# A graph, mixer and feed-forward kernel: four buffers for edge sums, and a constant row added elsewhere

## The chip, the cores and the metric

One core of one Trainium2 chip runs the whole program, in float32. The metric is the device time of one execution in microseconds (us). The engines are named as in the profile: PE (matrix products), DVE, ACT and POOL (elementwise work; POOL also issues the indirect transfers), SP (issues the plain transfers). Each engine runs its own list of instructions in order, and the lists wait for one another through semaphores.

## What is computed

The input is x with 50000 rows of 256, 25000 weighted edges (src, dst) sorted by dst, and small weights. The reference, cut to its steps:

```python
xn = layernorm(x)
# two graph convolutions over the edges, each: out = segment_sum((h @ W)[src] * norm, dst) + b
h1 = 0.9 * gcn(xn, W1, b1) + 0.1 * xn
h2 = 0.9 * gcn(h1, W2, b2) + 0.1 * h1
# linear attention with a gate
q, k, v = split(xn @ Wqkv)
context = einsum("nd,nv->dv", softmax(k, over n), v)          # per head
mix = (q @ context) * sigmoid(gelu(xn @ Wg1 + bg1) @ Wg2 + bg2) @ Wproj + bproj
x = x + h2 + mix
# feed-forward in the log domain: sign product times exp(log-sum-exp) + bias
x = x + lns_linear(layernorm(x), ffn_weight, ffn_bias)
```

The constant row of this document is the sum of what the two graph biases and the projection's bias add to every row of x alike (b1, b2 scaled, and bproj). It is one row of 256 values, the same for all 50000 rows.

## The kernel before

The rows of x are worked in 98 tiles of 512 rows: 128 partitions times 4 rows (ROWS). The last tile overlaps the one before it. The edges are padded to two blocks of 128 for each tile. A setup stage prepares the weights; then four passes go over the 98 tiles, with a barrier between passes:

- the first pass (names g_, about 184 to 834 us of the span) normalises x, forms the products of the first layer and writes them to memory, with a transposed copy of xn;
- the **keys pass** (k_, about 838 to 1672 us) computes the keys, the running softmax sums, the edge sums of the first graph layer, and the *initial rows* of the second layer: each row of xn, scaled, that later sums are added to (k_xb, stored to agg_d);
- the **mixing pass** (m_, about 1680 to 2590 us) computes attention output, gate and projection, the edge sums of the second layer, and the sum of it all;
- the last pass (f_, about 2592 to 3237 us) is the feed-forward block.

The edge sums work alike in the keys and the mixing pass. POOL gathers two blocks of 128 source rows by an indirect transfer (k_xg, L892). ACT and DVE scale them and split them into a high and a low part for the product (L1108, L996). PE multiplies them with a 0/1 matrix that adds edges of one destination (L1057, L1058). ACT copies the sums out of PE's accumulator into the buffer `comb` (take_sums, L1132 in the keys pass, L1498 in the mixing pass). POOL adds them to the rows in memory with a pair of accumulating indirect transfers (scatters, L915 and L1254). Two pairs may touch the same row, so each pair waits, on POOL, until every pair before it has landed. `comb` is a ring of two, so take_sums of tile a waits until the pairs of all tiles up to a-2 have landed:

```python
act.wait_ge(comb_p, a.t + 1)
after(act, scattered, 32 * (a.t - 1))
a_.activation(comb[a.b][:, :, 0:D], pC[:, :, :], ACT.Copy).then_inc(comb_r, 1)
```

The order of work on each engine is written by hand as a step function for tile a; `walk` runs it for the 98 tiles (four written out, 23 turns of a loop of four, two written out). In the keys pass:

- POOL, step a: scatters(a-1), gathers(a+3), of_roots(a+3) (two small copies, L901 and L903, that hand ACT and DVE the row statistics "roots"), of_edges(a+4) (L882).
- ACT, step a: exps(a) (L1116, L1117), base(a+1) (rows 0 and 1 of the initial rows, L1090), take_sums(a) (L1132), take_exps(a) (L1126), first_parts(a+2) (L1099), first_of_messages(a+1) (L1108).
- DVE, step a: the maximum of the keys (L977 to L983), the low parts of the messages (L996) and of x (L989), add_sums(a-1) (L1005), base(a+1) (rows 2 and 3 of the initial rows, two tensor_scalar, L948), the 0/1 matrix of a+1 (L960 to L972).
- PE, step a: keys (L207), exp_sums(a-1) (L1046, needs take_exps of a-1), edge_sums(a), exp_rows(a) (L1066).
- SP: loads three tiles ahead (k_xTf L845, the destination row L848, k_xt L852) and the store of the initial rows (L862), which waits for both halves of them.

In the mixing pass PE's step is the attention product (pO), edge sums, gate (L1434, L1435), half 0 of the projection of a-1, the hidden layer of a+1, half 1 of the projection. Each half of the projection (L1412) begins with a product of a matrix of ones with c_parts, the split constant row, which puts that row under all the rows of the result. ACT's step has the gelu (L1502, L1505), the high parts (L1482), the messages (L1474), the first half of own (L1492), take_sums (L1498), the gate's activation (L1513), the second half of own, and the high part of the gated rows (L1518). The split of the constant row, and of another row e, is made in the setup by DVE (L472 to L486).

Of the kernel before, what the change touches and what calls it, by code (L numbers as in the profile page):

```python
# [100 lines left out]
def build_gps(nc, x, src, dst, edge_weight, W1, b1, W2, b2, Wqkv, Wproj, bproj, ln_g, ln_b,  # L101
# [7 lines left out]
    with ExitStack() as ctx:  # L109
# [47 lines left out]
        c_parts, e_parts = (sb(n, [P, 2, D], f32r) for n in ("c_parts", "e_parts"))  # L157
# [63 lines left out]
        with ExitStack() as s0:  # L221
# [9 lines left out]
            rows2 = [sb0(n, [P, D]) for n in ("c_row", "e_row")]  # L231
            c_row, e_row = rows2
            row_hi, row_lo = ring0("row_hi", 2, [P, D], f32r), ring0("row_lo", 2, [P, D])
# [107 lines left out]
            def _(dve):  # L341
# [129 lines left out]
                for n in range(2):  # L471
                    last = v.tensor_copy(row_hi[n][:, :], rows2[n][:, :])  # L472
                ch.link(last)
                ch.now()
                for n in range(2):
                    last = v.tensor_tensor(row_lo[n][:, :], rows2[n][:, :], row_hi[n][:, :].bitcast(f32), ALU.subtract)
                ch.link(last)
                ch.now()
                for n in range(2):
                    last = v.tensor_scalar(row_lo[n][:, :], row_lo[n][:, :], ident[:, 1:2], None, ALU.mult)  # L480
                ch.link(last)
                ch.now()
                ch.end()
                for n, parts in enumerate((c_parts, e_parts)):
                    for r in range(2):
                        v.scalar_tensor_tensor(parts[:, r, :], row_hi[n][:, :].bitcast(f32), ident[:, 0:1], row_lo[n][:, :], ALU.mult, ALU.add)  # L486
# [326 lines left out]
        with ExitStack() as s2:  # L813
# [3 lines left out]
            ACT_ROWS, DVE_ROWS = (0, 1), (2, 3)  # L817
# [9 lines left out]
            comb = ring2("comb", 2, [P, 2, HW])  # L827
# [5 lines left out]
            hi_r, lo_r, xb0_r, xb1_r, st_r = sem("k_hi_r"), sem("k_lo_r"), sem("k_xb0_r"), sem("k_xb1_r"), sem("k_st_r")  # L833
# [7 lines left out]
            def _(sp):  # L841
                def load_tile(a):
                    if a.live():
# [5 lines left out]
                        after(sp, xb0_r, a.t - 3)  # L849
                        after(sp, xb1_r, a.t - 3)  # L850
# [3 lines left out]
                def store(a):  # L854
                    if not a.live():
                        return
                    if a.fixed() and a.t == TILES - 1:

                        sp.wait_ge(tile_out[1 - a.b], 16 * (TILES // 2))
                    sp.wait_ge(xb0_r, a.t + 1)  # L860
                    sp.wait_ge(xb1_r, a.t + 1)
                    sp.dma_start(tile_rows(agg2_d, a.t), flat(xb[a.b])).then_inc(tile_out[a.b], 16)  # L862
# [12 lines left out]
            def _(pool):  # L875
# [18 lines left out]
                def of_roots(a):  # L894
                    if not a.live():
                        return
                    after(pool, xb0_r, a.t - 3)
                    after(pool, xb1_r, a.t - 3)
# [6 lines left out]
                def scatters(a):  # L905
# [7 lines left out]
                    for c in range(2):  # L913
                        where = bass.IndirectOffsetOnAxis(rowi[a.u][:, c:c + 1], 0)
                        pool.indirect_dma_start(h1_d[:, :], where, comb[a.b][:, c, :], None, compute_op=ALU.add).then_inc(scattered, 16)  # L915
# [9 lines left out]
                for b in range(2):  # L925
                    pool.memset(comb[b][:, :, :], 0.0)
# [11 lines left out]
            def _(dve):  # L938
                v = nc.vector

                def base(a):
                    if not a.live():
                        return
                    dve.wait_ge(x_in[a.u], 48 * (a.i + 1))
                    dve.wait_ge(roots_r, a.t + 1)
                    after(dve, tile_out[a.b], 16 * a.uses())
                    for r in DVE_ROWS:
                        last = v.tensor_scalar(xb[a.b][:, r, :], xt[a.u][:, r, 0:D], roots[a.u][:, ROWS + r:ROWS + r + 1],  # L948
                                               roots[a.u][:, 2 * ROWS + r:2 * ROWS + r + 1], ALU.mult, ALU.add)
                    last.then_inc(xb1_r, 1)  # L950
# [129 lines left out]
            def _(act):  # L1080
                a_ = nc.scalar

                def base(a):
                    if not a.live():
                        return
                    act.wait_ge(x_in[a.u], 48 * (a.i + 1))
                    act.wait_ge(roots_r, a.t + 1)
                    after(act, tile_out[a.b], 16 * a.uses())
                    for r in ACT_ROWS:
                        last = a_.activation(xb[a.b][:, r, :], xt[a.u][:, r, 0:D], ACT.Identity,  # L1090
                                             bias=roots[a.u][:, 2 * ROWS + r:2 * ROWS + r + 1], scale=roots[a.u][:, ROWS + r:ROWS + r + 1])
                    last.then_inc(xb0_r, 1)
# [36 lines left out]
                def take_sums(a):  # L1129
                    act.wait_ge(comb_p, a.t + 1)  # L1130
                    after(act, scattered, 32 * (a.t - 1))
                    a_.activation(comb[a.b][:, :, 0:D], pC[:, :, :], ACT.Copy).then_inc(comb_r, 1)  # L1132

                def step(a):
                    exps(a)
                    base(a.ahead(1))
# [3 lines left out]
                    first_of_messages(a.ahead(1))  # L1140

                first_parts(At(0, 0))
                first_of_messages(At(0, 0))
                base(At(0, 0))
                first_parts(At(0, 1))
                act.wait_ge(init, 1)
# [3 lines left out]
        with ExitStack() as s3:  # L1150
# [12 lines left out]
            comb = ring3("comb", 2, [P, 2, D])  # L1163
# [56 lines left out]
            def _(pool):  # L1220
# [23 lines left out]
                def scatters(a):  # L1244
# [7 lines left out]
                    for c in range(2):  # L1252
                        where = bass.IndirectOffsetOnAxis(rowi[a.u][:, c:c + 1], 0)
                        pool.indirect_dma_start(agg2_d[:, :], where, comb[a.b][:, c, :], None, compute_op=ALU.add).then_inc(scattered, 16)  # L1254
# [137 lines left out]
            def _(pe):  # L1392
# [13 lines left out]
                def projection(a, half):  # L1406
# [5 lines left out]
                    te.matmul(pZ[:, half, :], ones[:, :], c_parts[:, :, :].rearrange("p a n -> p (a n)"), start=True, stop=False)  # L1412
                    for r in (2 * half, 2 * half + 1):
                        last = product(te, halves(pZ)[:, r, :], rows_of(parts, r), whole(wproj_s), False, r % 2 == 1)
# [50 lines left out]
            def _(act):  # L1465
# [29 lines left out]
                def take_sums(a):  # L1495
                    act.wait_ge(comb_p, a.t + 1)
                    after(act, scattered, 32 * (a.t - 1))
                    a_.activation(comb[a.b][:, :, :], pC[:, :, :], ACT.Copy).then_inc(comb_r, 1)  # L1498
# [250 lines left out]
```

## Time and profile before

| | us |
|---|---|
| three runs | 3238.29, 3243.08, 3243.78 (median 3243.08) |
| the profiled execution | 3238.8 |
| its span in the trace | 3237.1 |

The profiled execution's own time is 1.7 us longer than its span, and 4.3 us under the median.

Busy time over the whole span:

```profile
PE 3049.8 (94%) x16330; PEld 2565.2 (79%) x16330; DVE 2721.3 (84%) x6957; ACT 2305.1 (71%) x4221; POOL 2243.4 (69%) x2580
```

Each engine has its busy time in us, its share of the span and its number of instructions; PEld is the load of weights into PE, which overlaps its products. The shares are means over passes with different limits, so each pass is read by itself. In rows of the timeline the two first numbers are the start and the duration in us; what stands in brackets is the idle time of the engine before the instruction and what ended it; xN at the end says that N instructions are merged. A row of waits has the engine, what it was about to do, its line, whom it waited for, the total in us, how often, and the longest. A row of windows has a stretch, its length, the busy time of each engine, the granted clock of PE, the mean busy share of the 16 DMA engines, and GB/s.

### The profile page before, as it was taken

The numbers are of one execution on the slowest core, as the hardware profiler recorded it, in microseconds if no ns is written. First come the engines' busy times: TensorE is split into PE (matmuls) and PEld (weight loads), VectorE is DVE, ScalarE is ACT, GpSimd is POOL, SyncE is SP. The second block draws the span as 40 slices with busy tenths as digits, with TensorE's granted clock in tenths as the row PEclk, the third lists the DMA queues.
The fourth block names the chain that finished last, engine by engine and source line by source line (L and its number), as shares of the span: only waits on it lengthen the run. The fifth ranks groups of instructions, "written<-read, shape, count | busy, mean of one in ns | idle before, by whom it ended". The sixth has DMA issues, their size and how long they took to land. (4 is left out here: it accounts for less than half of the span.)

```text
span 3237.1 us, 66914 instructions
## 1 busy us (share of the span) xinstructions
PE 3049.8 (94%) x16330; PEld 2565.2 (79%) x16330; DVE 2721.3 (84%) x6957; ACT 2305.1 (71%) x4221; POOL 2243.4 (69%) x2580
## 2 busy tenths in 40 slices
PE   7869999999799999999979999999999979999998
PEld 4558888888688888888868888888888867777777
DVE  8979999999587777777758888888888779999997
ACT  0047777777577777777748888888888767777776
POOL 0037677777677787787757777777777667777776
PEclk9979999999899999999989999999999989999999
DMA  1049999999799999999979999999999767777775
GB/s 55 4 170 334 325 332 325 329 332 330 259 275 265 269 273 274 272 267 270 268 198 260 276 279 276 278 279 275 281 278 279 192 246 247 247 252 246 247 247 180
DMA packets 351014, 832.63 MB, mean 257 GB/s; under 512 B 46588, under 2 KB 174653, under 8 KB 350967
## 3 DMA queue, kind: packets, MB, share of 16 engines
q1 hardware_dynamic: 269431, 727.56, 65.2%
q0 software_dynamic: 81536, 104.53, 18.1%
q8 instruction: 19, 0.31, 0.0%
q14 instruction: 28, 0.23, 0.0%
HBM read 468.45 MB, written 363.47 MB: 257 GB/s over the span
## 5 line engine op out<-in xcount | busy, mean ns | idle before, releaser
L1589 POOL TENSOR_TENSOR f_x2b<-f_x,ffnb_row 128x256 f32<-128x256 f32 x392 | 357.4, 941 | 134.5 <-issue 72.1
L1254 POOL DMA_INDIRECT agg_d<-m_comb,m_rowi x196 | 319.4, 1630 | 145.6 <-DMA agg_d<-m_comb,m_rowi 58.2
L609 POOL TENSOR_TENSOR g_roots<-g_ve,minus_half 128x8 f32<-128x8 f32 x98 | 187.3, 1912 | 327.0 <-DVE g_ve L686 327.0
L915 POOL DMA_INDIRECT h_d<-k_comb,k_rowi x196 | 314.8, 1606 | 124.5 <-ACT k_comb L1132 38.7
L1046 PE MATMUL k_pG<-k_xt,k_en 128*128 128x257 f32 x1568 | 362.9, 383 | 22.1 <-ACT k_en L1126 21.1
L1687 PE MATMUL f_pA<-wabsT,f_absx 128*128 128x256 f32 x1568 | 370.1, 379 | 0.0
L1046 PEld LDWEIGHTS k_pG<-k_xt,k_en 128*128 128x128 f32 x1568 | 291.8, 189 | 88.8 <-ACT k_en L1126 33.8
L1687 PEld LDWEIGHTS f_pA<-wabsT,f_absx 128*128 128x128 f32 x1568 | 297.3, 190 | 41.7
L207 PE MATMUL g_pPQ<-wpq_hi,g_xTh 128*128 128x512 f32 x784 | 315.6, 403 | 0.0
L207 PE MATMUL g_pPQ<-wpq_hi,g_xTl 128*128 128x512 f32 x784 | 309.2, 394 | 0.0
L207 PE MATMUL g_pPQ<-wpq_lo,g_xTh 128*128 128x512 f32 x784 | 307.1, 392 | 0.0
L892 POOL DMA_INDIRECT k_xg<-q_d,k_info x196 | 262.3, 1338 | 59.5 <-issue 47.3
L795 ACT ACTIVATE g_qs<-g_pPQ,g_dv 128x256 f32<-128x256 f32 x392 | 184.6, 471 | 123.7 <-PE g_pPQ L207 123.3
L776 ACT ACTIVATE g_xn<-g_xt,g_roots 128x255 f32<-128x255 f32 x392 | 231.7, 592 | 53.5 <-DVE g_r L700 53.1
L1237 POOL DMA_INDIRECT m_xg<-h_d,m_info x196 | 214.4, 1094 | 60.1 <-issue 60.1
L643 POOL DMA_INDIRECT g_dvd<-dinv_d,g_info x196 | 196.0, 1000 | 48.0 <-issue 44.2
L977 DVE TENSOR_REDUCE k_blkmax<-k_pK 128x2 f32<-128x1024 f32 x98 | 120.0, 1224 | 125.4 <-PE k_pK L207 125.4
L207 PE MATMUL m_pZ<-wproj_hi,m_yTh 128*128 128x256 f32 x784 | 219.6, 280 | 0.0
L207 PE MATMUL m_pZ<-wproj_hi,m_yTl 128*128 128x256 f32 x784 | 219.2, 280 | 0.0
L207 PE MATMUL m_pZ<-wproj_lo,m_yTh 128*128 128x256 f32 x784 | 219.1, 279 | 0.0
L1704 ACT ACTIVATE f_xf<-f_x,f_nmr,f_rstd 128x256 f32<-128x256 f32 x392 | 203.2, 600 | 20.5 <-DVE f_nmr L1634 20.5
L1332 DVE SCALAR_TENSOR_TENSOR m_yT<-m_gT,m_pO 128x1024 f32<-128x1024 f32 x98 | 119.6, 1220 | 108.3 <-issue 107.8
(275 smaller groups left out, 9661.9 us busy)
## 6 DMA issues: line engine op xcount, KB each, us to landing
h_d<-g_h SPq DMA_DIRECT2D x98, 528.0 KB, 4.5
m_h<-h_d SPq DMA_DIRECT2D x98, 528.0 KB, 6.1
g_xt<-in_x SPq DMA_DIRECT2D x98, 512.0 KB, 6.0
xT_d<-g_xTf SPq DMA_DIRECT2D x98, 512.0 KB, 6.6
q_d<-g_qs SPq DMA_DIRECT2D x98, 512.0 KB, 4.5
k_xTf<-xT_d SPq DMA_DIRECT2D x98, 512.0 KB
k_xt<-in_x SPq DMA_DIRECT2D x98, 512.0 KB
agg_d<-k_xb SPq DMA_DIRECT2D x98, 512.0 KB, 5.3
```

The lines of the kernel that those rows point to most:

```text
L207: last = te.matmul(result, left(k, l), right(k, r), start=start and k == 0 and n == 0, stop=stop and k == 1 and n == len(PASSES) - 1)
L609: pool.tensor_tensor(roots[a.u][:, 0:2 * ROWS], ve[a.u][:, :], minus_half[:, :], ALU.pow).then_inc(root_r, 1)
L643: pool.indirect_dma_start(dvd[a.u][:, c:c + 1], None, dinv_d[:, :], where).then_inc(dvd_in[a.b], 16)
L776: done = a_.activation(xn[a.b][:, r, 0:D - 1], xt[a.u][:, r, 0:D - 1], ACT.Identity, bias=roots[a.u][:, 2 * ROWS + r:2 * ROWS + r + 1], sc ...
L892: pool.indirect_dma_start(xg[a.u][:, c, :], None, q_d[:, :], where).then_inc(g_in[a.u], 16)
L915: pool.indirect_dma_start(h1_d[:, :], where, comb[a.b][:, c, :], None, compute_op=ALU.add).then_inc(scattered, 16)
L1046: last = te.matmul(pG[:, c, 0:D + 1], en[a.b][:, r, c * P:(c + 1) * P], xt[a.u][:, r, :], start=r == 0, stop=r == ROWS - 1)
L1237: pool.indirect_dma_start(xg[a.u][:, c, :], None, h1_d[:, :], where).then_inc(g_in[a.u], 16)
L1254: pool.indirect_dma_start(agg2_d[:, :], where, comb[a.b][:, c, :], None, compute_op=ALU.add).then_inc(scattered, 16)
L1589: last = pool.tensor_tensor(x2b[a.b][:, r, :], x2[a.u][:, r, :], ffnb_row[:, :], ALU.add)
L1687: last = te.matmul(halves(pA)[:, r, :], absx[a.b][:, k, r * P:(r + 1) * P], wabsT[:, k, :], start=False, stop=r % 2 == 1 and k == 1)
L1704: last = a_.activation(xf[a.b][:, r, :], x2[a.u][:, r, :], ACT.Identity, bias=nmr[a.u][:, r:r + 1], scale=rstd[a.u][:, r:r + 1])
```

## The change

In the keys pass and in the mixing pass `comb` becomes a ring of four, and take_sums of tile a waits for the pairs up to tile a-4.

In the keys pass ACT makes all four initial rows of a tile: rows 0 and 1 of tile a+2 at the end of step a, rows 2 and 3 of a+1 after exps. A new semaphore xs_r says that they are made (the store, POOL and the loads used two semaphores before). DVE then adds the constant row c_row to all four rows in place with one instruction, and xb_r lets the store go.

In the mixing pass the product with ones is gone, and the projection's product starts its own accumulation. In the setup only the row e is split; c_row stays as it is. The ones themselves stay, since e_parts uses them.

```diff
-        c_parts, e_parts = (sb(n, [P, 2, D], f32r) for n in ("c_parts", "e_parts"))
+        e_parts, c_row = sb("e_parts", [P, 2, D], f32r), sb("c_row", [P, D])
...
-                for n in range(2):
-                    last = v.tensor_copy(row_hi[n][:, :], rows2[n][:, :])
-                ch.link(last)
+                ch.link(v.tensor_copy(e_hi[:, :], e_row[:, :]))
...
-                for n, parts in enumerate((c_parts, e_parts)):
-                    for r in range(2):
-                        v.scalar_tensor_tensor(parts[:, r, :], row_hi[n][:, :].bitcast(f32), ident[:, 0:1], row_lo[n][:, :], ALU.mult, ALU.add)
+                for r in range(2):
+                    v.scalar_tensor_tensor(e_parts[:, r, :], e_hi[:, :].bitcast(f32), ident[:, 0:1], e_lo[:, :], ALU.mult, ALU.add)
...
-            ACT_ROWS, DVE_ROWS = (0, 1), (2, 3)
...
-            comb = ring2("comb", 2, [P, 2, HW])
+            comb = ring2("comb", 4, [P, 2, HW])
...
-                        after(sp, xb0_r, a.t - 3)
-                        after(sp, xb1_r, a.t - 3)
+                        after(sp, xs_r, a.t - 3)
                         after(sp, g_p, a.t - 3)
...
-                    sp.wait_ge(xb0_r, a.t + 1)
-                    sp.wait_ge(xb1_r, a.t + 1)
+                    sp.wait_ge(xb_r, a.t + 1)
                     sp.dma_start(tile_rows(agg2_d, a.t), flat(xb[a.b])).then_inc(tile_out[a.b], 16)
...
-                        pool.indirect_dma_start(h1_d[:, :], where, comb[a.b][:, c, :], None, compute_op=ALU.add).then_inc(scattered, 16)
+                        pool.indirect_dma_start(h1_d[:, :], where, comb[a.u][:, c, :], None, compute_op=ALU.add).then_inc(scattered, 16)
...
-                for b in range(2):
+                for b in range(4):
                     pool.memset(comb[b][:, :, :], 0.0)
...
-                    dve.wait_ge(x_in[a.u], 48 * (a.i + 1))
-                    dve.wait_ge(roots_r, a.t + 1)
-                    after(dve, tile_out[a.b], 16 * a.uses())
-                    for r in DVE_ROWS:
-                        last = v.tensor_scalar(xb[a.b][:, r, :], xt[a.u][:, r, 0:D], roots[a.u][:, ROWS + r:ROWS + r + 1],
-                                               roots[a.u][:, 2 * ROWS + r:2 * ROWS + r + 1], ALU.mult, ALU.add)
-                    last.then_inc(xb1_r, 1)
+                    dve.wait_ge(xs_r, a.t + 1)
+                    every_row = c_row[:, :].rearrange("p (a n) -> p a n", a=1).broadcast_to([P, ROWS, D])
+                    v.tensor_tensor(xb[a.b][:, :, :], xb[a.b][:, :, :], every_row, ALU.add).then_inc(xb_r, 1)
...
-                def base(a):
+                def base(a, rows):
                     if not a.live():
                         return
-                    act.wait_ge(x_in[a.u], 48 * (a.i + 1))
-                    act.wait_ge(roots_r, a.t + 1)
-                    after(act, tile_out[a.b], 16 * a.uses())
-                    for r in ACT_ROWS:
+                    if 0 in rows:
+                        act.wait_ge(x_in[a.u], 48 * (a.i + 1))
+                        act.wait_ge(roots_r, a.t + 1)
+                        after(act, tile_out[a.b], 16 * a.uses())
+                    for r in rows:
                         last = a_.activation(xb[a.b][:, r, :], xt[a.u][:, r, 0:D], ACT.Identity,
                                              bias=roots[a.u][:, 2 * ROWS + r:2 * ROWS + r + 1], scale=roots[a.u][:, ROWS + r:ROWS + r + 1])
-                    last.then_inc(xb0_r, 1)
+                    if ROWS - 1 in rows:
+                        last.then_inc(xs_r, 1)
...
-                    after(act, scattered, 32 * (a.t - 1))
-                    a_.activation(comb[a.b][:, :, 0:D], pC[:, :, :], ACT.Copy).then_inc(comb_r, 1)
+                    after(act, scattered, 32 * (a.t - 3))
+                    a_.activation(comb[a.u][:, :, 0:D], pC[:, :, :], ACT.Copy).then_inc(comb_r, 1)
 
                 def step(a):
                     exps(a)
-                    base(a.ahead(1))
+                    base(a.ahead(1), (2, 3))
                     take_sums(a)
                     take_exps(a)
                     first_parts(a.ahead(2))
                     first_of_messages(a.ahead(1))
+                    base(a.ahead(2), (0, 1))
...
-                    te.matmul(pZ[:, half, :], ones[:, :], c_parts[:, :, :].rearrange("p a n -> p (a n)"), start=True, stop=False)
                     for r in (2 * half, 2 * half + 1):
-                        last = product(te, halves(pZ)[:, r, :], rows_of(parts, r), whole(wproj_s), False, r % 2 == 1)
+                        last = product(te, halves(pZ)[:, r, :], rows_of(parts, r), whole(wproj_s), True, True)
```

The mixing pass gets the same two edits to `comb` and take_sums as the keys pass.

## Rows read from the trace of the kernel before

**Rows 1.** Windows: a stretch inside the keys pass, one inside the mixing pass.

```profile
900.00:1600.00 700.00, 681.24 (x3564) 578.45 (x3563) 553.60 (x1700) 516.70 (x1103) 549.08 (x589) 1.00 0.95 271
1750.00:2480.00 730.00, 730.00 (x4351) 645.09 (x4350) 619.75 (x968) 613.61 (x1049) 573.46 (x566) 1.00 0.97 277
```

**Rows 2.** Waits of ACT in the keys pass, 900 to 1600 us.

```profile
ACT k_comb L1132 <- DMA h_d<-k_comb,k_rowi: 153.4, 83, 3.0
```

**Rows 3.** Timeline of ACT, first tiles of the keys pass: copies of the sums.

```profile
916.28 0.60 ACT L1132 ACTIVATE k_comb<-k_pC 128x512 f32<-128x512 f32 x1 [0.22 <-PE k_pC L1058]
924.14 0.60 ACT L1132 ACTIVATE k_comb<-k_pC 128x512 f32<-128x512 f32 x1
933.09 0.60 ACT L1132 ACTIVATE k_comb<-k_pC 128x512 f32<-128x512 f32 x1 [1.23 <-DMA h_d<-k_comb,k_rowi]
```

**Rows 4.** Timeline of POOL, the same tiles: scatters, a pair for each tile.

```profile
906.29 1.78 POOL L915 DMA_INDIRECT h_d<-k_comb,k_rowi  x1 [0.30 <-issue]
913.96 1.63 POOL L915 DMA_INDIRECT h_d<-k_comb,k_rowi  x1 [2.75 <-DMA h_d<-k_comb,k_rowi]
...
925.62 1.58 POOL L915 DMA_INDIRECT h_d<-k_comb,k_rowi  x1 [0.30 <-issue]
934.02 1.63 POOL L915 DMA_INDIRECT h_d<-k_comb,k_rowi  x1 [2.54 <-ACT k_comb L1132]
```

**Rows 5.** Timeline of POOL in the middle of the keys pass.

```profile
1305.80 1.63 POOL L915 DMA_INDIRECT h_d<-k_comb,k_rowi  x1 [0.72 <-ACT k_comb L1132]
1307.73 1.58 POOL L915 DMA_INDIRECT h_d<-k_comb,k_rowi  x1 [0.30 <-issue]
1309.62 1.99 POOL L892 DMA_INDIRECT k_xg<-q_d,k_info  x1 [0.31 <-DVE k_msg_lo L996]
...
1313.02 0.24 POOL L903 COPY k_xt<-std_all 128x4 f32 x1
...
1313.54 1.63 POOL L915 DMA_INDIRECT h_d<-k_comb,k_rowi  x1 [0.17 <-issue]
...
1317.36 1.16 POOL L892 DMA_INDIRECT k_xg<-q_d,k_info  x1 [0.31 <-issue]
```

**Rows 6.** Timeline of ACT over the same tiles.

```profile
1304.87 0.60 ACT L1132 ACTIVATE k_comb<-k_pC 128x512 f32<-128x512 f32 x1 [2.12 <-DMA h_d<-k_comb,k_rowi]
...
1307.74 0.92 ACT L1108 ACTIVATE k_msg_hi<-k_xg,k_info 128x256 fp32r<-128x256 f32 x2
...
1312.66 0.60 ACT L1132 ACTIVATE k_comb<-k_pC 128x512 f32<-128x512 f32 x1 [1.78 <-DMA h_d<-k_comb,k_rowi]
```

**Rows 7.** Timeline of DVE over the same tiles.

```profile
1309.49 1.22 DVE L989 TENSOR_TENSOR k_xTl<-k_xTf,k_xTh 128x1024 fp32r<-128x1024 f32 x1
...
1311.55 0.73 DVE L948 TENSOR_SCALAR k_xb<-k_xt,k_roots 128x256 f32<-128x256 f32 x2
```

**Rows 8.** Windows: the stretch in which the bulk loads of one tile move.

```profile
1304.40:1309.40 5.00, 4.62 (x21) 3.58 (x20) 3.13 (x13) 4.53 (x10) 3.88 (x6) 1.00 1.02 353
```

**Rows 9.** Timeline of PE in the mixing pass: the product with ones.

```profile
2097.22 0.39 PE L1412 MATMUL m_pZ<-c_parts,ones 128*128 128x512 f32 x1
2097.45 0.28 PE L207 MATMUL m_pZ<-wproj_hi,m_yTh 128*128 128x256 f32 x1
```

**Rows 10.** Timeline of ACT in the mixing pass.

```profile
2059.68 0.90 ACT L1492 ACTIVATE m_own<-m_h,m_dd 128x256 f32<-128x256 f32 x2
2060.48 0.58 ACT L1498 ACTIVATE m_comb<-m_pC 128x512 f32<-128x512 f32 x1
2061.16 1.26 ACT L1513 ACTIVATE m_gT<-m_pGt,bg2c 128x512 f32<-128x512 f32 x2
...
2069.54 0.57 ACT L1498 ACTIVATE m_comb<-m_pC 128x512 f32<-128x512 f32 x1
```

**Rows 11.** Timeline of DVE in the setup: the split of the constant row.

```profile
180.69 0.43 DVE L476 TENSOR_TENSOR i_row_lo<-i_c_row,i_row_hi 128x256 f32<-128x256 f32 x1
...
182.14 0.88 DVE L486 SCALAR_TENSOR_TENSOR c_parts<-i_row_hi,ident,i_row_lo 128x256 fp32r<-128x256 f32 x2
```

## What the change does to the time, predicted

> **What bounds the kernel now.** I read the busy time by stretch first, one stretch inside each pass that the change touches [rows 1]. In the mixing pass PE has no idle time at all and the DMA engines are at 0.97. In the keys pass PE stands at 681.24 of 700 us, and the DMA share is 0.95. ACT is far from full in both (516.70 of 700, 613.61 of 730), so ACT has room for work that is moved to it, as long as no wait is moved with it.
>
> The waits of ACT in the keys pass come next [rows 2]: 153.4 us in 83 waits at L1132, the copy of the edge sums into k_comb, for a DMA on h_d. That is the ring of two: the copy of tile a needs the scatter pair of tile a-2 landed. The start of the pass shows the same code before this wait bites [rows 3]: the copies come every 7.86 us (916.28 to 924.14), the pace of PE; the one at 933.09 then waits 1.23 us for the scatters. From there to 1304.87 [rows 6] are 45 tiles, or 8.26 us each. So the wait that a ring of four removes seems worth 0.40 us a tile, and some 86 tiles run like this.
>
> The question is whether the copy waits for the scatters, or the whole pass does. On POOL [rows 5] the pair issued at 1305.80 ends at 1307.73 + 1.58 = 1309.31; the landing of its rows releases the copy of 1312.66 [rows 6] and, 0.88 us behind that, the next pair at 1313.54. Each pair waits, in its own code (L915), for every pair before it; the change leaves that wait alone. This turn of the chain is 1313.54 - 1305.80 = 7.74, the mean one 8.26, whatever depth the ring has. **The chain of scatter pairs, 8.26 us, not the ring, sets the pass; PE's 7.86 is under it.** The ring decides how far the copies can run ahead of the pairs, and so at what phase of a tile the pairs are issued.
>
> That phase has a price. Take the gap from the end of a pair's issue to the start of the next pair. Locked as now, with the second scatter issued 2.86 us after the last copy began (1304.87 to 1307.73), it is 1313.54 - 1309.31 = 4.23 in this turn and 8.26 - 3.51 = 4.75 in the mean (3.51 is the issue, 1305.80 to 1309.31). In the first tiles, where the copies ran free, the pairs fell behind. The second issue at 906.29 [rows 4] came 5.7 us after its copy (two steps of 7.86 before 916.28), and the gap was 913.96 - 908.07 = 5.89. The one at 925.62 came 9.34 after its copy of 916.28, and the gap was 934.02 - 927.20 = 6.82. Over those two tiles the pairs came every (934.02 - 913.96) / 2 = 10.03 us while copies came every 7.86. The lock of the ring of two holds the pairs at the phase with the smaller gap: they are issued while the bulk loads move (DMA share 1.02 between 1304.4 and 1309.4 [rows 8]) and land behind them, before the next burst.
>
> **The change, part by part.**
>
> *Ring of four, keys pass.* The copy of tile a now needs only tiles up to a-4 landed; its wait goes. What is late next is on ACT as well: rows 0 and 1 of the initial rows of tile a+2 are now written at the end of step a, and need roots of a+2. POOL writes those in its step a-1, behind the scatter pair of a-2 and the gathers of a+2. From a pair's start to the end of these copies is 1305.80 to 1313.02 + 0.24 = 1313.26, 7.46 us [rows 5]. The new rows follow the message parts of the step, which end at 1307.74 + 0.92 = 1308.66, 3.79 us after the copy [rows 6]. So the copies drift ahead until the pair of a-2 starts 7.46 - 3.79 = 3.67 us ahead of copy a, or, at a step near 8.8, 5.1 us after copy a-1 where it is 0.93 now (1304.87 to 1305.80); the ACT queue behind this wait (exps, rows 2 and 3, the copy) then holds PE through the exponentials. The second scatter is then issued 5.1 + 1.93 = 7.0 us after a copy, between the two free-run points: a gap of 5.89 + (7.0 - 5.7) / (9.34 - 5.7) x 0.93 = 6.2 us, and with the 3.51 of issue a step of 9.7. Against that stands that the free tiles loaded the DMA engines to the full: 0.95 x 8.26 = 7.85 us of work a tile in steps of 7.86. A longer step thins this load (7.85 / 8.8 = 0.89), and the gap shrinks. Ends: 7.86 (PE alone, below today) and 9.7 (the free-run gap). I take 8.8, rather under the middle of 8.26 and 9.7: in phase the case is nearest to the free tiles, in load to the locked ones. Term: 0.54 x 86 = **+46 us** (ends -34 and +124).
>
> *Base rows moved to ACT.* Two more rows cost ACT about 1.1 us a tile; its idle time at L1132 alone was 153.4 / 85 = 1.8 a tile. Nothing, once the phase term is counted. The initial rows are double buffered and wait for the store of the same buffer, issued over a tile earlier: nothing. DVE drops 0.73 [rows 7] and takes an add of 128x1024 with two SBUF inputs, like the 1.22 of L989: +0.49 on an engine busy 553.60 of 700, ahead of the maximum, which has idle time before it. The store on SP goes out 0.5 later, with the next load behind it, three tiles ahead of its use: nothing. POOL's two more buffer clears fall before the first tile's copy: nothing to +1.
>
> *The product with ones, mixing pass.* Two matmuls of 512 columns a tile leave PE, 0.23 from start to start [rows 9]: 0.46 us a tile, and PE has no idle time [rows 1]. 98 tiles give -45, the one end. But a loop through ACT and DVE is nearly as long as PE's step of 9.06 (2060.48 to 2069.54 [rows 10]): the gate's activation of 2061.16 starts only 0.10 after the end of the copy before it, where an ACT instruction with its input ready starts 0.10 before (2059.68 + 0.90 against 2060.48). So at most 0.20 a tile comes free before this loop binds, -20 in all; and the DMA work, 0.97 x 9.06 = 8.79, leaves 0.27. With both so near I take half, 0.10 x 98 = **-10 us** (0 to -20). The ring of four does nothing there, for the same gate sits on ACT's own rows and no DMA wait stands in the row of its copy.
>
> *Setup.* The constant row's split leaves DVE: 0.43 + 0.88 us [rows 11] and a cast, **-1.5 us** (0 to -2), as DVE goes straight on from here.
>
> **Sum**: 46 - 10 - 1.5 = +35. The profiled execution took 3238.8, 4.3 under the median of 3243.1; the sum gives 3274 against the one and 3278 against the other. I give **3276**.
>
> **The rivals.** 0.2% (6.5 us) is about what a measurement of this kernel can tell from no change.
>
> A, faster: *the gap doesn't grow*. Place: the landing of the pair in the keys pass. If the scatters at the new phase still free the next pair after 4.75 us in the mean, the step stays at 8.26 (decision point: a gap of 4.81, since 0.06 x 86 = 5 is what the other terms give beyond 6.5), and only -10 and -1.5 are left: 3227 to 3232. The thinner load speaks for it; the 5.89 and 6.82 of [rows 4] against. Here the ring does nothing in either pass. Chance 0.22.
>
> B, faster: *the chain shortens to PE's pace*, 7.86: -34 - 11.5, 3193 to 3197. It needs a mean gap of 4.35. The turn of 7.74 [rows 5] had less; no free tile in [rows 4] did. Chance 0.08.
>
> C, slower: *POOL's own step becomes the bound*. The gather at 1309.62 ran while DVE's two-input L989 did (1309.49 to 1310.71) and took 1.99; the one at 1317.36 took 1.16 [rows 5, 7]. The new add is a second such stretch of 1.2 a tile: if it hits the other gather, POOL's 7.74 becomes 7.74 + 0.83 = 8.57, +0.31 x 86 = +27, 3254 to 3259 in all. Against it: gathers run inside the gap of 4.2, so part is hidden. Chance 0.12. The Trainium skill, in "SBUF — State Buffer", section "Who interferes with whom", says that a DVE instruction with two SBUF inputs contends with a GpSimd instruction that reads SBUF; the two gathers agree. By that rule the old two-scalar rows left POOL alone and the new add does not, which speaks against the change.
>
> D: the gap grows only a little, a step of 8.3 to 8.45: no change that can be told. Chance 0.10.
>
> **How the numbers follow.** The forecast (8.5 to 9.4 a step, 3248 to 3325) has 0.48. Slower is that and C, 0.60; faster is A and B, 0.30; the same 0.10. The range runs from A with the full 20 us in the mixing pass (3218) to a step of 9.4 (3325); B's 0.08 and about 0.08 above lie outside. The forecast's own range is 3248 to 3325.
>
> **What would show it.** In the profile after: no DMA wait at the copy of the sums; ACT waiting for POOL's roots ahead of the rows 0 and 1; second scatters some 7 us after a copy and a mean gap over 5; copies every 8.8. In the mixing pass a step near 8.96, with PE idle for the first time; if the step there is 8.6, the loop was misread. Copies every 8.26 or less in the keys pass, or no wait for the roots, would make the prediction wrong.

## The result and the profile after

| | us | ratio to before, 95% interval |
|---|---|---|
| before, beside it | 3243.43 (3238.29 to 3246.5) | |
| the changed kernel | 3348.73 (3319.79 to 3363.68) | 1.0317 (1.029 to 1.0344) |
| its profiled execution | 3360.47, span 3358.5 | |

The change costs 105 us in the medians, 121.4 us between the two profiled spans. The issue of the last scatter pair of the keys pass ended at 1668.02 before and at 1801.25 after: +133.2. That of the mixing pass ended at 2581.94 and 2703.23: of the 133.2, 121.3 are left, so the mixing pass gives back 11.9. The last pass adds nothing. All of the loss is in the keys pass.

Windows after, for the same stretches as [rows 1]:

```profile
900.00:1600.00 700.00, 595.43 (x3056) 510.61 (x3055) 506.19 (x1385) 511.22 (x1089) 482.43 (x498) 0.98 0.86 231
1750.00:2480.00 730.00, 703.09 (x4059) 614.44 (x4058) 603.80 (x985) 586.87 (x1028) 527.53 (x558) 0.98 0.96 270
```

In the first row every engine is less busy, the DMA engines too (0.95 before, 0.86 now). No engine is full, so the pass is held by a chain of waits. (The second window begins while the keys pass is still ending.) Waits of ACT after, 900 to 1600 us:

```profile
ACT k_xb L1074 <- POOL k_xt L890: 177.2, 61, 4.4
...
ACT k_comb L1117 <- DMA h_d<-k_comb,k_rowi: 0.4, 2, 0.2
```

The wait for the landing at the copy of the sums, 153.4 us in [rows 2], is 0.4. In its place ACT waits 177.2 us for POOL's roots ahead of its initial rows. Over 80 tiles in the middle of the pass the copies come every 9.83 us (8.29 over the same 80 tiles before). One turn, timeline of ACT after:

```profile
1305.05 0.58 ACT L1117 ACTIVATE k_comb<-k_pC 128x512 f32<-128x512 f32 x1
...
1307.90 0.93 ACT L1093 ACTIVATE k_msg_hi<-k_xg,k_info 128x256 fp32r<-128x256 f32 x2
1312.08 1.09 ACT L1074 ACTIVATE k_xb<-k_xt,k_roots 128x256 f32<-128x256 f32 x2 [3.25 <-POOL k_xt L890]
...
1315.30 0.58 ACT L1117 ACTIVATE k_comb<-k_pC 128x512 f32<-128x512 f32 x1
```

and of POOL and SP after:

```profile
1305.16 1.63 POOL L902 DMA_INDIRECT h_d<-k_comb,k_rowi  x1 [2.22 <-DMA h_d<-k_comb,k_rowi]
1307.10 1.58 POOL L902 DMA_INDIRECT h_d<-k_comb,k_rowi  x1 [0.31 <-issue]
...
1311.77 0.18 POOL L890 COPY k_xt<-std_all 128x4 f32 x1
...
1314.66 1.63 POOL L902 DMA_INDIRECT h_d<-k_comb,k_rowi  x1 [2.59 <-DMA h_d<-k_comb,k_rowi]
```

```profile
1311.82 0.58 SPq L841 DMA_DIRECT2D k_xt<-in_x  x1
1316.83 0.37 SPq L850 DMA_DIRECT2D agg_d<-k_xb  x1
1317.45 0.33 SPq L835 DMA_DIRECT2D k_xTf<-xT_d  x1
```

Read them as a loop of waits. The pair at 1305.16 is followed by the gathers and the roots (1311.95). ACT, waiting since 1308.83, writes rows 0 and 1, then exps, rows 2 and 3, and the copy at 1315.30. The next pair starts at 1314.66, when the rows of the pair before have landed. The store waits for all four rows and DVE's add, so it is issued at 1316.83, 2.17 us behind the start of a pair, with the load of xTf behind it at 1317.45. In the kernel before SP's issues stood ahead of the pair of 1305.80 in [rows 5]:

```profile
1302.44 0.57 SPq L852 DMA_DIRECT2D k_xt<-in_x  x1
1303.91 0.37 SPq L862 DMA_DIRECT2D agg_d<-k_xb  x1
1304.53 0.33 SPq L845 DMA_DIRECT2D k_xTf<-xT_d  x1
```

The store stood 1.89 us ahead of the pair, xTf 1.27. Over the pairs from 900 to 1600 us the store stood 1.41 ahead in the mean before and stands 1.70 behind after. From the end of the pair's issue to the next pair it is 1314.66 - 1308.68 = 5.98 after (mean 6.02), 4.23 in [rows 5] (mean 4.75 to 4.77).

In the mixing pass, timeline of ACT after, to set beside [rows 10]:

```profile
2070.72 0.58 ACT L1484 ACTIVATE m_comb<-m_pC 128x512 f32<-128x512 f32 x1
2079.56 0.57 ACT L1484 ACTIVATE m_comb<-m_pC 128x512 f32<-128x512 f32 x1
```

8.84 us in this turn, 8.89 in the mean of 80 tiles, against 9.07.

### The profile page after: what moved, and what is told of

Read it like the earlier page. It is cut to its first block and busy times, and to the rows that moved or that the text cites. A ratio compares the mean times of both kernels' runs of the same rounds, so it can differ in the third digit from the quotient of the medians.

```text
span 3358.5 us, 66280 instructions
## 1 busy us (share of the span) xinstructions
PE 3044.0 (91%) x16134; PEld 2561.0 (76%) x16134; DVE 2762.2 (82%) x6854; ACT 2387.5 (71%) x4417; POOL 2234.2 (67%) x2582
## 5 line engine op out<-in xcount | busy, mean ns | idle before, releaser
L902 POOL DMA_INDIRECT h_d<-k_comb,k_rowi x196 | 345.7, 1764 | 233.3 <-DMA h_d<-k_comb,k_rowi 191.0
L1241 POOL DMA_INDIRECT agg_d<-m_comb,m_rowi x196 | 329.5, 1681 | 169.7 <-DMA agg_d<-m_comb,m_rowi 105.6
L1074 ACT ACTIVATE k_xb<-k_xt,k_roots 128x256 f32<-128x256 f32 x392 | 213.2, 594 | 229.0 <-POOL k_xt L890 222.3
L933 DVE TENSOR_TENSOR k_xb<-k_xb,c_row 128x1024 f32<-128x1024 f32 x98 | 120.2, 1227 | 184.3 <-ACT k_xb L1074 184.0
L880 POOL DMA_INDIRECT k_xg<-q_d,k_info x196 | 206.5, 1053 | 59.5 <-issue 46.7
L1049 PE MATMUL k_pE<-ident,k_eT 128*128 128x128 f32 x784 | 110.0, 285 | 133.8 <-ACT k_alpha L1102 133.8
```

The source lines that it names most:

```text
L880: pool.indirect_dma_start(xg[a.u][:, c, :], None, q_d[:, :], where).then_inc(g_in[a.u], 16)
L902: pool.indirect_dma_start(h1_d[:, :], where, comb[a.u][:, c, :], None, compute_op=ALU.add).then_inc(scattered, 16)
L1241: pool.indirect_dma_start(agg2_d[:, :], where, comb[a.u][:, c, :], None, compute_op=ALU.add).then_inc(scattered, 16)
```

## Experiments

All kernels but e2, e5, e6 and e12 start from the changed kernel. "Ratio" is the time against that of the kernel before, measured beside it. "Keys step" and "mixing step" are the mean distance of the copies of the sums over 80 tiles of the profiled execution; "gap" is the mean time in the keys pass, about 900 to 1660 us, from the end of a pair's issue to the next pair.

| kernel | us, median | ratio, 95% | keys step | gap | mixing step |
|---|---|---|---|---|---|
| before | 3243.4 | | 8.29 | 4.77 | 9.07 |
| changed | 3348.7 | 1.029 to 1.034 | 9.83 | 6.02 | 8.89 |
| e1 ring of two | 3247.2 | 0.9997 to 1.0042 | 8.46 | 4.98 | 9.00 |
| e2 before, ring of four | 3270.8 | 1.0079 to 1.0113 | 8.55 | 5.13 | 9.07 |
| e3 roots first | 3256.7 | 1.0034 to 1.0094 | 8.54 | 4.97 | 8.83 |
| e4 row in an accumulator bank | 3348.8 | 1.0319 to 1.0376 | 9.31 | 5.74 | 8.83 |
| e5 before, no product with ones | 3227.4 | 0.9918 to 1.0001 | 8.24 | 4.72 | 9.10 |
| e6 before, row added on DVE | 3258.4 | 1.0021 to 1.0091 | 8.57 | 5.06 | 9.12 |
| e7 late store | 3316.5 | 1.0211 to 1.0253 | 8.95 | 5.31 | 9.10 |
| e8 late store, ring of two | 3253.7 | 1.0025 to 1.0053 | 8.45 | 4.96 | 9.07 |
| e9 ring of two, bank | 3239.8 | 0.9973 to 1.0015 | 8.48 | 4.99 | 8.97 |
| e10 e9 and degrees first | 3232.1 | 0.9963 to 1.0007 | 8.42 | 4.89 | 8.85 |
| e11 e3, bank, degrees first | 3224.9 | 0.9945 to 0.9973 | 8.28 | 4.75 | 8.83 |
| e12 before, ring of four, roots first | 3259.9 | 1.0046 to 1.0087 | 8.44 | 4.98 | 9.07 |

### e1: the ring of two back

```diff
-            comb = ring2("comb", 4, [P, 2, HW])
+            comb = ring2("comb", 2, [P, 2, HW])
...
-                    after(act, scattered, 32 * (a.t - 3))
+                    after(act, scattered, 32 * (a.t - 1))
```

> The changed kernel with the ring of the keys pass set back to two; moved rows, added constant row and mixing pass stay changed. Theory (the chain of scatter pairs sets the pass, and its gap depends on when the store and the next loads are issued beside the pair, which the wait for the roots shifted): the copy is held by the landing again, the roots are there before ACT needs them, copies every 8.2 to 8.4 us, the mixing pass keeps its 0.18 a tile: 3215 to 3235 us. Rival 1 (the moved rows and the two-input add themselves cost, whatever the ring): stays at 3320 to 3360.

3247.2: 101 us come back. ACT waits for the landing at the copy again (113.8 us in 78 waits) and never for the roots. With the ring of two the moved rows and the add cost little. The time is somewhat over what was expected, and the keys step stays 0.17 over before; that remainder is taken up in e6, e8 and e9.

### e2: the ring of four in the keys pass alone

```diff
-            comb = ring2("comb", 2, [P, 2, HW])
+            comb = ring2("comb", 4, [P, 2, HW])
...
-                    after(act, scattered, 32 * (a.t - 1))
+                    after(act, scattered, 32 * (a.t - 3))
```

> The kernel before with a ring of four in the keys pass and nothing else. Theory: the copies run ahead of the pairs until the base rows of a+1 wait for their roots, a tile earlier than in the changed kernel; the store then falls near the start of the pair or behind it, gap 5 to 6: 3270 to 3340 us. Rival 1 (the ring is harmless, the moved rows cost): 3236 to 3250. Rival 2 (the ring frees the pass to PE's pace): 3205 to 3215.

+30 us. The ring alone makes the kernel slower, although it takes away the largest wait of ACT. Waits of ACT, 900 to 1600 us:

```profile
ACT k_xb L1090 <- POOL k_xt L903: 158.6, 65, 3.4
```

The 153.4 us of [rows 2] are gone from the copy (1.0 is left), and 158.6 stand at the roots of a+1. The parts don't add up: the ring of four alone adds 0.26 us to the step, the moved rows and the add with a ring of two 0.17 (e1), and all together 1.54. No run puts the moved rows alone, or the add alone, beside a ring of four, so which of the two makes up the rest stays open.

### e3: the roots ahead of the pair

```diff
                 def step(a):
+                    of_roots(a.ahead(3))
                     scatters(a.ahead(-1))
                     gathers(a.ahead(3))
-                    of_roots(a.ahead(3))
```

> The changed kernel with POOL's copies of the roots of a+3 moved ahead of the scatter pair and the gathers in its step. Theory: ACT no longer waits for the roots; the copies run ahead until the messages wait for their gathers or the ring of four binds, and the step goes with where the store then falls: a mean gap under 5 gives 8.3 or less (3230 and under), one of 6 stays at 9.6 (3340). The wait for POOL at the base rows goes either way. Rival (the new wait on ACT itself is the whole cost): 3190 to 3215, copies every 7.9.

92 of the 105 us are gone, for moving two small copies in POOL's order. This is the clearest of the runs on the cause: the loss hangs on the roots being handed over behind the pair. ACT's wait didn't vanish, though:

```profile
ACT k_msg_hi L1093 <- DMA k_xg<-q_d,k_info: 92.5, 56, 4.5
```

ACT now waits for the gathers, the next thing that POOL issues behind the pair. The rival of a pass at 7.9 fell: without a wait for the roots the step is still 8.5. The forecast that a gap under 5 gives 8.3 or less missed as well: 4.97 and an issue of 3.59 make 8.56.

### e4: the constant row in an accumulator bank

```diff
+                v.tensor_copy(pCrow[:, :], c_row[:, :])
...
-                    every_row = c_row[:, :].rearrange("p (a n) -> p a n", a=1).broadcast_to([P, ROWS, D])
+                    every_row = pCrow[:, :].rearrange("p (a n) -> p a n", a=1).broadcast_to([P, ROWS, D])
```

> The changed kernel with the constant row copied once to an accumulator bank, so that the add on DVE reads one operand from SBUF and not two. Theory: second scatters of 2.0 to 2.5 us beside the add go back to 1.58, but the gap grows by about as much, since the landing waits for the loads anyway: the same within 15 us of the changed kernel, 3330 to 3365. Rival 3 (the add holds POOL up, and that is the cost): the mean issue of a pair goes from 3.87 to 3.5 and 25 to 35 us come back: 3295 to 3325.

The groups of instructions on POOL, 900 to 1600 us, in the changed kernel:

```profile
L902 POOL DMA_INDIRECT h_d<-k_comb,k_rowi x142 | 251.5, 1771 | 173.6 <-DMA h_d<-k_comb,k_rowi 145.9 <-issue 21.1 <-ACT k_xb L1074 3.4
L880 POOL DMA_INDIRECT k_xg<-q_d,k_info x143 | 151.0, 1056 | 43.6 <-issue 33.6 <-DVE info_all L955 10.1
```

and with the bank:

```profile
L902 POOL DMA_INDIRECT h_d<-k_comb,k_rowi x150 | 248.8, 1659 | 175.9 <-DMA h_d<-k_comb,k_rowi 140.1 <-issue 28.1 <-DVE info_all L955 3.9
```

With one SBUF operand in the add a scatter's issue takes 1659 ns in the mean instead of 1771. In the changed kernel the 52 second scatters that overlap an add took 2.00 us in the mean, the 25 others 1.65. The rule that the prediction cites, from the Trainium skill's "SBUF — State Buffer", section "Who interferes with whom", agrees with both: an add with two inputs in SBUF contends with POOL's reads, one with a single input there doesn't. The median stayed at 3348.8: most pairs wait for a landing anyway (140.1 us here). The four executions range from 3311.6 to 3360.8, so a gain of some 10 us can't be excluded. (The profiled execution was the fastest, 3311.6, so its steps are under what the median stands for.)

### e5 and e6: the product with ones out, the row added without the move

e5 drops the product and puts nothing in its place, so that the result lacks the constant row:

```diff
-                    te.matmul(pZ[:, half, :], ones[:, :], c_parts[:, :, :].rearrange("p a n -> p (a n)"), start=True, stop=False)
```

> The kernel before with the product of ones left out of the mixing pass and nothing in its place (the constant row is not added at all). Prices that edit alone. Theory (the ACT and DVE loop binds right behind PE): sums copied every 8.83 to 9.0 us there, 3220 to 3236 us, keys pass as before at 8.26 to 8.29. Rival (PE alone sets the mixing pass): 8.6 a tile, 3193 to 3200.

3227.4, about -13 us, and PE has idle time at last (busy 715.76 of 730 us). But two of the four executions took 3213 and 3214 and two 3241, the interval reaches 1.0001, and the profiled one is one of the two longer ones: its mixing step didn't fall at all (9.10, in neither forecast). So e5 neither gives the product's price with any certainty nor shows where the faster executions gained. Waits of ACT in the mixing pass, 1750 to 2480 us:

```profile
ACT m_comb L1497 <- DMA agg_d<-m_comb,m_rowi: 13.2, 21, 1.5
```

With the product out, the ring of two of this pass begins to hold ACT; in the kernel before no such wait stands in this stretch. So the ring of four has a wait to take away here, once the product is gone. That this gains time is not shown: e7 and e8 have the ring of four in this pass and steps of 9.10 and 9.07.

e6 adds the row on DVE behind its own rows 2 and 3, with everything else of the keys pass as before:

```diff
-                    last.then_inc(xb1_r, 1)
+                    last.then_inc(row_steps1, 1)
+                    dve.wait_ge(row_steps1, 3 * a.t + 1)
+                    dve.wait_ge(xb0_r, a.t + 1)
+                    v.tensor_tensor(xb[a.b][:, :, :], xb[a.b][:, :, :], every_row, ALU.add).then_inc(xb1_r, 1)
```

> The kernel before with the product of ones gone and the constant row added on DVE behind its own two rows; ring of two, rows 0 and 1 of a+1 on ACT and rows 2 and 3 on DVE as before. Prices the add without the move to ACT. If the add (1.2 us on DVE, store 1.2 later) is what made the keys pass 8.46 with the ring of two and moved rows: again 8.4 to 8.5 and 3235 to 3255 us. If the moved rows did: 8.3 and 3220 to 3235.

8.57 and 3258.4, the first of the two cases (the time a little above it): with a ring of two, adding the row in this pass goes with 0.2 to 0.3 more a tile, moved rows or not.

### e7 and e8: the store one tile later

```diff
-            xb = ring2("xb", 2, [P, ROWS, D])
+            xb = ring2("xb", 4, [P, ROWS, D])
...
-                    store(a)
+                    store(a.ahead(-1))
                     load_tile(a.ahead(3))
```

> The changed kernel with the store of the initial rows one tile later (four buffers for them), so that SP no longer waits for DVE's add ahead of the next loads and issues store and loads in one burst behind the load of xt, ahead of the pair. Ring of four and the wait for the roots stay. Theory (the gap depends on the store and the loads that SP issues in the middle of the pair): gap under 5 again, copies every 8.2 to 8.6, 3215 to 3260 us. Rival 4 (the wait for the roots holds the pass by itself, wherever the store falls): gap 6, 3320 to 3360.

3316.5: a third of the loss comes back, and the expectation failed. The burst moved together, but from 900 to 1600 us the store stood ahead of the pair in 49 turns and behind its start in 28, and ACT still waited 124.7 us for the roots. POOL and SP of this kernel in one of the 28:

```profile
1231.56 1.63 POOL L904 DMA_INDIRECT h_d<-k_comb,k_rowi  x1 [0.17 <-POOL k_info L872]
1233.50 1.58 POOL L904 DMA_INDIRECT h_d<-k_comb,k_rowi  x1 [0.30 <-issue]
1241.88 1.63 POOL L904 DMA_INDIRECT h_d<-k_comb,k_rowi  x1 [3.36 <-DMA h_d<-k_comb,k_rowi]
```

```profile
1231.08 0.59 SPq L842 DMA_DIRECT2D k_xt<-in_x  x1
1231.97 0.37 SPq L851 DMA_DIRECT2D agg_d<-k_xb  x1
1232.74 0.33 SPq L836 DMA_DIRECT2D k_xTf<-xT_d  x1
```

Three large transfers are issued within 2 us around the start of the pair, and the next pair comes 1241.88 - 1235.08 = 6.80 us after the end of its issue. Over the pass the gap is 4.60 in the mean where xTf was issued up to 3 us ahead of the pair (48 pairs) and 6.42 where it was issued up to 4 us behind (30).

> The same late store on the changed kernel with the ring of the keys pass set back to two. Theory: an earlier burst lets the rows land earlier, gap 4.0 to 4.6, copies every 7.9 to 8.2: 3195 to 3235 us. Rival: the store's place does nothing when the copies are held by the landing: 3235 to 3255, as with the ring of two alone.

3253.7: no gain over e1; an earlier store than in e1 did not shorten the gap, so this theory fell for the ring of two.

### e9 to e11: what could be kept

> The changed kernel with the ring of two in the keys pass, and the constant row read from an accumulator bank. With the ring of two alone, 52 of 85 pairs had no wait ahead of them and came 4.73 us after the one before (4.11 in the kernel before): POOL's own small copies were stretched beside the two-input add. Theory C (in this version the add holds POOL up): that gap goes to 4.1 to 4.3, copies every 8.25 to 8.35, 3218 to 3235 us. Rival (the landing alone sets it): copies stay at 8.46, 3238 to 3255.

(e1 with the diff of e4.) Pairs with no wait fell from 52 to 28 and POOL's roots copies from 384 and 308 ns to 274 and 225, but the step stayed at 8.48, the rival's case. The intervals of e9 (3239.8) and e1 overlap: the add's hold on POOL is there, and with the ring of two easing it did not shorten the step.

e10 moves POOL's copy of the degrees ahead of the pair in the mixing pass:

```diff
                 def step(a):
+                    of_degrees(a)
                     scatters(a.ahead(-1))
                     gathers(a.ahead(3))
-                    of_degrees(a)
```

> As the run with the ring of two and the accumulator bank, and in the mixing pass POOL's copy of the degrees (dd) is moved ahead of the scatter pair. In three of the profiles without the product of ones the mixing pass ran at 9.0 to 9.1 a tile, with ACT waiting at own for that copy, in three at 8.83 to 8.89 without that wait. Theory (the copy behind the pair ties the pass to the scatters, as the roots do in the keys pass): 8.83 to 8.9 here, and 10 to 25 us under the run without this edit where that one is at 9.0 or more: 3200 to 3222 us. Rival (the transfers, not the copy): 9.0 or more stays possible, no difference.

The mixing step is 8.85 and ACT has no wait at own any more; the medians differ by 8 us, but the intervals overlap, so the time doesn't settle it. 3232.1 lies above the 3200 to 3222 of the theory.

> The changed kernel with ring of four, the roots ahead of the pair, the constant row in the accumulator bank, and the degrees ahead of the pair in the mixing pass. With the roots first alone it was 8.54 in the keys pass, 41 of 84 pairs without a wait at a gap of 4.71. If POOL's stretched copies set that: 8.2 to 8.35 and 3200 to 3225 us. If the wait for the gathers at the messages does: 8.5 and 3235 to 3255.

(e3 with the diffs of e4 and e10.) 3224.9, ratio 0.9945 to 0.9973: 0.4% faster than before and the only kernel here whose interval lies wholly under it. Windows, the same stretches as [rows 1]:

```profile
900.00:1600.00 700.00, 682.44 (x3572) 584.11 (x3571) 597.58 (x1615) 600.76 (x1273) 523.93 (x589) 1.00 0.97 271
1750.00:2480.00 730.00, 730.00 (x4300) 641.78 (x4299) 635.08 (x991) 620.53 (x1076) 556.12 (x579) 1.00 1.00 285
```

The keys pass is where it was before (8.28), and the mixing pass keeps its 0.24 a tile. There PE is busy 730.00 of 730 us and the DMA engines stand at 1.00, so either may be its bound now. In the keys pass e11 differs from e3 by the accumulator bank alone, and the step fell from 8.54 to 8.28; all five executions of e11 (3223.9 to 3231.5) lie under all nine of e3 (3243.5 to 3282.6). So with the roots handed over first the add's hold on POOL does count, though it didn't show in the times of e4 and e9.

### e12: the ring of four and the roots first, without the moved rows

(The diffs of e2 and e3 on the kernel before.)

> The kernel before with the ring of four in the keys pass (which alone cost 29 us, with 158.6 us of ACT waiting at its base rows for POOL's roots) and POOL's copies of the roots moved ahead of the scatter pair. Theory (the ring of four costs only through that wait): the wait goes, copies every 8.3 or less, 3225 to 3246 us. Rival (copies that run further ahead of the pairs cost by their phase, whatever holds ACT): 8.5 and 3262 to 3280.

3259.9, 22 us over the kernel before beside it, where e2 was 30 over; the intervals of the two overlap. The time lies between the two cases, but my theory that the ring costs only through the wait for the roots fell. ACT waits 103.9 us for the gathers instead. The copies still run ahead to the next thing behind the pair, and SP's issues go with them. Two tiles in a row, POOL and SP of this kernel:

```profile
1298.42 1.72 POOL L915 DMA_INDIRECT h_d<-k_comb,k_rowi  x1 [0.84 <-DMA h_d<-k_comb,k_rowi]
1300.45 1.58 POOL L915 DMA_INDIRECT h_d<-k_comb,k_rowi  x1 [0.30 <-issue]
1308.13 1.63 POOL L915 DMA_INDIRECT h_d<-k_comb,k_rowi  x1 [2.42 <-DMA h_d<-k_comb,k_rowi]
1310.07 1.58 POOL L915 DMA_INDIRECT h_d<-k_comb,k_rowi  x1 [0.30 <-issue]
1316.09 1.63 POOL L915 DMA_INDIRECT h_d<-k_comb,k_rowi  x1 [0.91 <-DMA h_d<-k_comb,k_rowi]
```

```profile
1299.22 0.37 SPq L862 DMA_DIRECT2D agg_d<-k_xb  x1
1299.88 0.34 SPq L845 DMA_DIRECT2D k_xTf<-xT_d  x1
...
1307.07 0.37 SPq L862 DMA_DIRECT2D agg_d<-k_xb  x1
1307.69 0.33 SPq L845 DMA_DIRECT2D k_xTf<-xT_d  x1
```

Where the store and xTf are issued 0.80 and 1.46 us behind the start of the pair, the gap is 1308.13 - 1302.03 = 6.10. Where they are issued 1.06 and 0.44 ahead of the next pair, it is 1316.09 - 1311.65 = 4.44. The same holds over the keys passes of twelve kernels (all but e5 and e10), 900 to 1660 us, for the pairs that waited more than 0.35 us (the issue of xTf against the start of the pair, worked out from the timelines of POOL and SP):

```
xTf against the pair, us   -2..-1   -1..0   0..1   1..2   2..3   3..4
pairs                          92     232    126     72     79     52
mean gap, us                 4.85    4.90   5.28   5.93   6.42   6.11
```

Beyond the table stand 35 pairs with xTf 2 to 3 us ahead (4.98) and 11 with it 3 to 4 ahead (5.93). This is a relation between two times and not yet a cause. The store and the other loads move along with xTf, no run moved the bulk transfers and nothing else, and the two that moved the store in SP's order (e7, e8) missed their forecasts.

## Why the prediction was wrong, by its own steps

The direction was right, and so were the first steps: the wait at the copy went, a wait for POOL's roots took its place, the chain of pairs sets the keys pass, and its gap grew. Why and how far it grew was wrong (+46 forecast for that pass, +133 in the profiled execution), and the time lay above the range. Step by step:

- *The phase* failed, and it is the step that the size hangs on. I put the pair of a-2 3.67 us ahead of copy a, which is where the wait for the roots begins. The place where it settles is one step of ACT further: the copy that follows the roots comes 3.22 us after ACT goes on (1312.08 to 1315.30), and the pair of a-2 starts 0.11 behind copy a in that turn (1305.05 to 1305.16), 0.91 ahead of it in the median. The second scatter, forecast some 7 us after the last copy, comes 2.05 after it there and 1.77 in the mean of 900 to 1600 us, against 3.01 before. By my scale of 5.7 and 9.34 us that would have been a small gap, and it is the large one.
- *The scale* itself was misread. In the locked state I counted from the last copy (2.86), for the pair of 925.62 in [rows 4] from the copy of 916.28. The last copy there is that of 924.14 in [rows 3], 1.48 ahead, so the gap of 6.82 belongs to 1.48 and not to 9.34. What the gap goes with is where SP's store and loads stand against the pair. In the free tile of 925.62, whose pair started at 923.68, they stood as they do after the change, behind the start of the pair:

```profile
925.18 0.36 SPq L862 DMA_DIRECT2D agg_d<-k_xb  x1
925.83 0.34 SPq L845 DMA_DIRECT2D k_xTf<-xT_d  x1
```

- *The store's delay* was costed at 0.5 us and nothing. Through the wait of DVE's add for the moved rows the store went from 1.9 ahead to 2.2 behind in the turns shown. That the moved rows and the add cost nothing holds nearly with a ring of two (e1), and not with a ring of four.
- *The gap* failed as well. I took a step of 8.8 between 8.26 and 9.7, since a thinner load of the DMA engines was to pull the gap back. The load did thin, to 0.86, and the gap stayed at 6.02. The upper end of 6.2 was near it by luck, as it was worked out for a phase that didn't come.
- *The issue of a pair* was taken as 3.51. It is 3.87 in the mean after, since the add overlaps many of the second scatters. Rival C had this mechanism, but on the gathers, which went from 1368 to 1056 ns, and in e4, where the hold is eased, the median stayed.
- *The product with ones*: -10 forecast, -12 in the profiled execution; e5's -13 is not clear of no change. The step of 8.89 is near the 8.96 of the text. That no DMA wait stands at the copy of this pass did not hold in e5, where the ring of two begins to hold ACT once the product is gone.
- *Setup*: -1.5. The first instruction of DVE on a loaded tile starts at 185.87 instead of 187.45, 1.6 earlier, but the first copy of the keys pass only 0.28 earlier.
- *Rivals*: A, B and D are excluded by the gap of 6.02 and the step of 9.83.

Two things stay open. That the place of the bulk transfers makes the gap grow is borne out by the twelve kernels and not isolated by an edit. And why adding the row in the keys pass costs 0.2 to 0.3 a tile with the ring of two (e1, e6, e8, e9) is not known: neither POOL's hold nor the store's place alone explains it there.

## What to carry to other kernels

A deeper ring takes a wait away only to show the next one. Before deepening it, follow each engine's list to the next thing it needs from the engine that runs the slow chain, and hand that over ahead of the chain's own instruction: two small copies, moved, were worth 92 us here. When a chain of transfers sets a pass, ask where in its turn the bulk transfers are issued, and solve for where the loop of waits settles, not for where the first wait begins.

## What the runs showed of the hardware

In these runs the gap behind a scatter pair goes with what is issued beside it rather than with how busy the DMA engines are in the mean: at a share of 0.86 the gap was 6.02, at 0.97 (e11) 4.75.

PE's granted clock fell for short stretches in the changed kernel. It was 0.98 in the mean of the keys pass (900 to 1600 us), with PE busy 595.43 of 700 us, and 1.00 before, with 681.24. Nearly all of that stretch is at the upper level, 2.4 GHz (62 of 70 windows of 10 us show 1.00). In one tile PE stood idle for 2.15 us up to 1241.63, and soon after it ran at the lower level, 1.2 GHz, before the clock rose again:

```profile
1243.00:1245.00 2.00, 2.00 (x6) 1.58 (x6) 1.89 (x8) 1.88 (x6) 1.70 (x2) 0.50 0.51 60
```

So here a wait of PE for another engine was followed by a stretch at the lower clock. How much of the loss that makes was not measured.
